# Choosing two experts inside the last slots of latent attention

### What does this kernel compute?

```python
def _L3_ffn_ref(x, gate_w, expert_bias, w1, b1, w2, b2, w3, b3, sw1, ...):
    xf = x.reshape(-1, Dv)
    logits = xf @ gate_w.T
    scores = jax.nn.sigmoid(logits)
    biased = logits + expert_bias[None, :]
    _, topk_idx = jax.lax.top_k(biased, TOP_K)             # TOP_K = 2, E = 16
    topk_w = jnp.take_along_axis(scores, topk_idx, axis=-1)
    topk_w = topk_w / (topk_w.sum(-1, keepdims=True) + 1e-10)
    gatew = (jax.nn.one_hot(topk_idx, E) * topk_w[..., None]).sum(1)
    for e in range(E):
        h = jax.nn.silu(xf @ w1[e].T + b1[e]) * (xf @ w3[e].T + b3[e])
        y = y + gatew[:, e:e + 1] * (h @ w2[e].T + b2[e])
...
x = x + s * g      # s = latent attention(xn), g = silu(experts(xn))
```

### What was edited?

The stage `route` is gone. Its VectorE chain is cut into four parts, which stand in the slots 64 to 67 of VectorE's program in latent attention, each behind what the slot held before. The sigmoid of the logits is computed as 1 / (1 + exp(-v)): the exponential on ScalarE in slot 66, the addition and the reciprocal on VectorE. The experts' weights are loaded by the same six transfers at the start of the attention stage, and GpSimd's two memsets stand ahead of its first decay multiplication.

```diff
-    SEMS = (92, 11, 24, 19, 53, 24, 3, 24)
+    SEMS = (92, 11, 24, 19, 53, 27, 24)
...
             def _(sp):
                 ready_next(sp)
+                for n in ("w1", "w3", "w2", "b1", "b3", "b2"):
+                    sp.dma_start(wts[n][:], d["x3_" + n]).then_inc(s_ld, 16)
+                sp.wait_ge(s_ld, ONE + 16 * 6)
...
                     if s % 4 == 1 and s >= 9:
                         projected((s - 9) // 4)
+                    if s == NS + 2:
+                        nc.scalar.activation(sg[:], by_tile, ACT.Exp, scale=-1.0).then_inc(s_sig, 1)
...
+                def first_choice():
+                    dve.wait_ge(s_v, ONE + B)
+                    ch.did(nc.vector.tensor_tensor(bi[:], by_tile, eb[:, None, :].broadcast_to([P, NT, NX]), ALU.add))
+                    ch.settle()
+                    first_largest(ch, bi[:], NX, rank, top[:], hot[:], tmp[:])
+
+                def second_choice():
+                    ch.did(nc.vector.scalar_tensor_tensor(out=bi[:], in0=hot[:], scalar=-3e38, in1=bi[:], op0=ALU.mult, op1=ALU.add))
+                    ch.settle()
+                    first_largest(ch, bi[:], NX, rank, top[:], hot2[:], tmp[:])
+
+                def sigmoids():
+                    ch.did(nc.vector.tensor_tensor(hot[:], hot[:], hot2[:], ALU.add))
+                    dve.wait_ge(s_sig, ONE + 1)
+                    ch.did(nc.vector.tensor_scalar(sg[:], sg[:], 1.0, None, ALU.add))
+                    ch.settle()
+                    ch.did(nc.vector.reciprocal(sg[:], sg[:]))
+                    ch.settle()
+                    ch.did(nc.vector.tensor_tensor(sg[:], sg[:], hot[:], ALU.mult))
+
+                def shares():
+                    ch.settle()
+                    ch.did(nc.vector.tensor_reduce(den[:], sg[:], AX.X, ALU.add))
+                    ch.settle()
+                    ch.did(nc.vector.tensor_scalar(den[:], den[:], 1e-10, None, ALU.add))
+                    ch.settle()
+                    ch.did(nc.vector.reciprocal(den[:], den[:]))
+                    ch.settle()
+                    nc.vector.tensor_tensor(gates[:, :, 0:NX], sg[:], over_experts(den), ALU.mult)
 
                 for s in range(SLOTS):
                     if 0 <= s - L < NS:
                         copy(s - L)
...
                     if 0 <= s - 1 < NS:
                         maximum(s - 1)
+                    if s == NS:
+                        first_choice()
+                    if s == NS + 1:
+                        second_choice()
+                    if s == NS + 2:
+                        sigmoids()
+                    if s == NS + 3:
+                        shares()
...
                 mask_keys(0)
+                nc.gpsimd.memset(gates[:, :, NX + 1:P], 0.0)
+                nc.gpsimd.memset(gates[:, :, NX], 1.0)
                 for s in range(NS):
...
-    def route(rlog, gates, wts):
-                nc.scalar.activation(sg[:], v, ACT.Sigmoid).then_inc(s_sig, 1)
...
-        latent_attention(rlog, wl)
+        latent_attention(rlog, wl, gates, wts)
-        route(rlog[:], gates, wts)
         experts_ffn(gates, wts)
```

More of the change, by code:

```diff
@@ L2020, in build, with latent_attention @@
     CLAMP = 10000.0
-    def latent_attention(rlog, wl):
+    def latent_attention(rlog, wl, gates, wts):
         own = ExitStack()
@@ L2041, in latent_attention @@
         s_t, s_ta, s_td, s_av, s_ri, s_on, s_wo, s_so = (sem("b_" + n) for n in ("t", "ta", "td", "av", "ri", "on", "wo", "so"))
+        top, tmp, den = (sb(own, "r_" + n, [P, NT]) for n in ("top", "tmp", "den"))
+        hot, hot2, sg, bi = (sb(own, "r_" + n, [P, NT, NX]) for n in ("hot", "hot2", "sg", "bi"))
+        s_ch, s_sig, s_ld = (sem("r_" + n) for n in ("ch", "sig", "ld"))
+        by_tile = rlog[:].rearrange("p (t e) -> p t e", e=NX)
         NS = 4 * B
@@ L2240, in normalise @@
                     nc.vector.tensor_tensor(oT[:, b % 2], ps[:, 6, 0:T], ri[:, b % 2], ALU.mult).then_inc(s_on, 1)
+                ch = Chain(dve, s_ch)
+                over_experts = lambda v: v[:, :, None].broadcast_to([P, NT, NX])
+                def first_choice():
[24 more added lines that the diff above has]
+                    nc.vector.tensor_tensor(gates[:, :, 0:NX], sg[:], over_experts(den), ALU.mult)
                 for s in range(SLOTS):
@@ L2268, in _ @@
                         mask_keys(s // 4 + 1)
-        own.close()
-    def route(rlog, gates, wts):
[L2273 to L2294, removed]
-                nc.scalar.activation(sg[:], v, ACT.Sigmoid).then_inc(s_sig, 1)
[L2297 to L2318, removed]
         own.close()
```

### What does the profiler show before the change?

One profiled execution on the slowest core, in us unless ns is written; L12 is line 12 of the kernel. 1 busy time (PEld: TensorE's weight loads), 2 busy tenths in 40 slices (PEclk: granted clock), 3 DMA queues, 4 the chain that ended last, 5 costly groups with the idle time before them and its releaser, 6 DMA issues. The chain is left out here.

```text
span 2034.4 us, 42494 instructions
## 1 busy us (share of the span) xinstructions
PE 1863.4 (92%) x17384; PEld 1333.7 (66%) x17397; DVE 1399.6 (69%) x2043; ACT 1215.3 (60%) x2386; POOL 791.1 (39%) x506
## 2 busy tenths in 40 slices
PE   7999999996998768799999999996799999969998
PEld 5888774444887557566767666664566666646665
DVE  3333346766998973587878787873799999955554
ACT  4434445675543675466767676664699999952222
POOL 2111115652000660034444444444788888830000
PEclk9999999997999998899999999997799999989999
DMA  3100000000000002000000000000000000015442
GB/s 84 31 26 23 23 15 1 1 1 0 1 1 10 1 1 65 14 2 2 1 2 2 1 2 2 2 2 1 1 2 2 2 2 2 1 42 127 95 95 58
DMA packets 34465, 37.90 MB, mean 19 GB/s; under 512 B 7680, under 2 KB 22688, under 8 KB 34272
## 3 DMA queue, kind: packets, MB, share of 16 engines
q1 hardware_dynamic: 34272, 35.17, 6.8%
HBM read 32.61 MB, written 2.56 MB: 17 GB/s over the span
## 5 line engine op out<-in xcount | busy, mean ns | idle before, releaser
L2265 POOL TENSOR_TENSOR b_lg<-b_lg,b_decay 128x2048 f32<-128x2048 f32 x64 | 291.0, 4547 | 51.1 <-DVE b_lg L2229 51.0
L1947 POOL TENSOR_TENSOR gl_AT<-gl_AT 128x768 f32<-128x768 f32 x64 | 130.2, 2034 | 298.6 <-DVE gl_AT L1892 298.6
L2192 ACT ACTIVATE b_lg<-b_lg,b_nm 128x256 f32<-128x256 f32 x512 | 217.5, 501 | 6.9 <-DVE b_nm L2234 6.9
L2229 DVE TENSOR_SCALAR b_lg<-ps 128x2048 f32<-128x2048 f32 x64 | 146.7, 2291 | 38.1 <-PE ps L2094 36.9
L2111 PE MATMUL ps<-eye,b_lg 128*128 128x128 f32 x1024 | 140.5, 281 | 14.5 <-ACT b_lg L2192 13.8
L2234 DVE TENSOR_REDUCE b_nm<-b_lg 128x8 f32<-128x2048 f32 x64 | 145.7, 2276 | 1.7 <-POOL b_lg L2265 1.5
L2111 PEld LDWEIGHTS ps<-eye,b_lg 128*128 128x128 f32 x1024 | 113.4, 143 | 47.8 <-ACT b_lg L2192 23.6
L232 DVE TENSOR_TENSOR_SCAN m_g<-m_du,m_a 128x1028 f32<-128x1028 f32 x64 | 140.9, 2275 | 2.8 <-ACT m_a L204 1.3
L171 PE MATMUL ps<-m_diag,m_g 128*128 128x128 f32 x1024 | 128.7, 286 | 14.3 <-DVE m_g L232 11.2
L171 PEld LDWEIGHTS ps<-m_diag,m_g 128*128 128x128 f32 x1024 | 123.0, 199 | 22.6 <-DVE m_g L232 21.2
L2430 ACT ACTIVATE x_a<-ps,x_b 128x512 f32<-128x512 f32 x72 | 49.5, 687 | 134.7 <-PE ps L2382 121.7
(11 more groups left out here) (387 smaller groups left out, 4612.5 us busy)
## 6 DMA issues: line engine op xcount, KB each, us to landing
x_gb<-gate_rows SPq DMA_DIRECT2D x14, 1024.0 KB, 9.6
l_w<-in_wl SPq DMA_DIRECT2D x12, 386.5 KB, 3.1
x_res<-in_x SPq DMA_DIRECT2D x8, 256.0 KB, 4.1
x_gb<-gate_rows SPq DMA_DIRECT2D x16, 128.0 KB, 2.9
out<-x_res SPq DMA_DIRECT2D x8, 256.0 KB, 2.3
x_w<-in_x_w SPq DMA_DIRECT2D x3, 576.0 KB, 4.6
l_spread<-kw_rows SPq DMA_DIRECT2D x12, 64.0 KB
l_spread<-kw_rows SPq DMA_DIRECT2D x12, 48.0 KB
```

Of the source, the lines that this page charges most:

```text
L1947: nc.gpsimd.tensor_tensor(A[:, 0], A[:, 0], A[:, 1], ALU.add).then_inc(s_sum, 1)
L2192: ins = nc.scalar.activation(lg[:, s % LG, k // 2, k % 2], lg[:, s % LG, k // 2, k % 2], ACT.Exp, bias=nm[:, s % LG, k:k + 1])
L2229: nc.vector.tensor_scalar(lg[:, s % LG].rearrange("p g t k -> p (g t k)"), ps[:, 0:4].rearrange("p g k -> p (g k)"), -CLAMP, CLAMP, ALU.ma ...
L2265: nc.gpsimd.tensor_tensor(lg[:, s % LG].rearrange("p g t k -> p g (t k)"), lg[:, s % LG].rearrange("p g t k -> p g (t k)"), decay[:].rearr ...
```

### How long did it take before?

| what | value |
|---|---|
| median of 3 runs | 2034.63 us (2034.5 to 2037.44) |
| the profiled execution's own time | 2036.2 us |
| its span in the trace | 2034.4 us |
| TensorE busy over the span | 92% |
| VectorE, ScalarE, GpSimd busy | 69%, 60%, 39% |
| 1800 to 1812 us: VectorE, TensorE, ScalarE busy | 1.41, 9.89, 6.70 us of 12.00 |
| 1812 to 1826 us: VectorE, TensorE, ScalarE busy | 11.58, 0.81, 2.29 us of 14.00 |
| 1836 to 1900 us: TensorE, VectorE busy | 64.00, 35.11 us of 64.00 |
| GpSimd idle before its first decay multiplication (1432.07) | 4.66 us |
| GpSimd's memsets of the gates in the stage `route` | 3.06 and 0.15 us |
| ScalarE's table load for the sigmoid | 1.28 us, from 1812.89 |

### What did the forecast say?

VectorE was taken as the bound, only where the change acts: 1816.6 + 0.2 waiting + 1.9 tail = 1818.7 instead of 1825.4, 6.7 us less, perhaps 0.3 more behind. Forecast 2027.7 us, 8 in 10 for 2024.9 to 2030.3.

### Faster or slower?

The kernel needs nearly the same time, 0.23% less.

| what | before | after |
|---|---|---|
| median, 8 runs each | 2037.03 us (2034.5 to 2038.58) | 2032.78 us (2029.65 to 2034.55) |
| span of the profiled execution | 2034.4 us | 2031.0 us |
| last maximum's end to the first transposition of the gates | 26.51 us | 22.26 us |

The ratio is 0.9977, with a 95% interval of 0.9967 to 0.9988: the kernel is faster by 4.25 us by the medians. The last line of the table is the piece of the trace that the change rebuilds (1798.88 to 1825.39 us before, 1799.08 to 1821.34 us after, with the start of TensorE's first product of the transposition as its end), and it is shorter by the same 4.25 us. That the two agree to the last digit is luck: the spans of the two profiled executions differ by 3.4 us, and runs of one kernel lie up to 5 us apart here.

What follows compares the result with a forecast made beforehand.

Steps and rivals of the forecast that it cites:

- the overlap: End of attention: the serial choice of experts on VectorE, 12.16 us while TensorE stands still, moves its start to 1798.88.
- the longer chain: Choice on VectorE: grows by one pass of 128x512, at most 0.7 us, and a reciprocal of 128x512, 3.35 us.
- The step that failed: Attention's last slots: first choice delays a copy from 1799.60 to about 1803.2; TensorE, ScalarE follow; at most 0.2 us waiting.
- VectorE's own work: After the last maximum: 12.2 + 0.7 + 3.4 us of choice and 1.4 us of copies, done at about 1816.6.
- The tail: From the last normalisation to the stage's end: 1.9 us, as before, so the experts start at 1818.7.
- the stage behind: The experts' stage after attention: moves unchanged, perhaps 0.3 us quicker where TensorE's idle stretch is shorter.
- The rival: Attention's 64 slots: memsets, loads or tiles' places add 0.12 us each, 7.7 in all, about 2035.6 us; no separate chance.

### Why was the prediction right in its direction and wrong in its size?

**The main cause of the measured gain.** The 12.2 us chain of the choice, for which TensorE stood still, now runs on VectorE while it would have idled in attention's last slots. With the whole choice moved behind the last normalisation, all else as changed, the piece from the last maximum to the first transposition of the gates took 28.62 us instead of 22.26 us, and 26.51 us before the change. So the overlap is worth 6.4 us. The longer chain costs 3.7 us of it (15.87 against 12.16 us), and the stage's border that went away gives 1.6 us back, as the choice no longer waits for the last projection. 6.4 - 3.7 + 1.6 is 4.3 us, against 4.25 us measured. The prediction had the overlap and the longer chain: it called VectorE the bound, moved the start of the chain to the last maximum, and priced the reciprocal of 128x512 at 3.35 us from two small ones; it took 3.35 us. The Trainium skill (VectorE: DVE Perf Modes, Walkthrough: the 8-slice pipeline in each mode) says that a reciprocal is an iterated divide, which repeats its step. The trace agrees in so far as a reciprocal is dear, 6.25 ns for a column against about 1.35 ns in a product of 128x512 (0.69 us).

**The step that failed.** After its last maximum VectorE still makes two copies of transposed pieces, which TensorE waits for. The prediction said that the first choice ahead of the first of them moves that copy to about 1803.2 us, that TensorE and ScalarE follow by about 3.5 us, and that this adds at most 0.2 us of waiting. The first two held: the copy began at 1803.33, and TensorE had idled 3.41 us. The waiting was 2.89 us, in two pieces:

- 1.59 us for the last copy. TensorE did not merely follow. After the idle time its granted clock was 0.57 of full in 1804 to 1808 us, and the weighing of one unit took 3.18 us (1805.04 to 1808.22) instead of 1.93 us before (1800.93 to 1802.86). So the last copy came 6.50 us behind the one before it instead of 5.49 us; a part of the 1.25 us was made up, as TensorE had stood idle for 0.45 us ahead of the next transposition before and no longer did. That is 1.01 us of the wait. The other 0.58 us are there at full clock too, where the prediction had 0.2 at most: with only one pass of the choice ahead of the first copy, the clock stayed at full and VectorE, with as much work between the two copies, waited 0.58 us. The Trainium skill (TensorE: Matmul & The Clock Gate, Part 1: The HAM clock gate) says that the clock has two levels and follows how busy the engine has been; this trace agrees, with 1.00 before the wait and 0.50 in 1805 to 1807 us behind it.
- 1.30 us for ScalarE's exponential of the logits, which stands behind three copies of the same late slot and ended at 1812.38, while VectorE was free at 1811.12. The prediction had no term for it. VectorE had one pass of the choice left between that slot's copy and the addition, while the exponential ended 2.55 us behind the start of the copy. With the exponential alone moved into ScalarE's idle time one slot earlier, the piece took 20.88 us, 1.38 less.

Both hang on the order on VectorE: with only one pass of the choice ahead of the first copy, the second choice behind the last copy and nothing else changed, the last copy waited 0.58 us, the exponential was through 2.3 us before it was asked for, and the piece took 19.94 us, 2.3 us less (1.01 + 1.30). The exponential still ended 2.55 us behind the start of the copy there, so its wait came from too little work behind the copy, and not from the held-up TensorE. The prediction's own figure for the changed kernel was 19.8 us. That this kernel comes so near is luck: its last copy waits 0.4 us longer and its tail is 0.5 us longer than forecast, and VectorE's own work 0.8 us shorter.

**The tail.** The prediction took 1.9 us from the last normalisation to the start of the experts, as before. It took 2.42 us (1818.92 to 1821.34), since TensorE was at its lower level again (it had stood idle for 4.58 us ahead of it, 1.41 us before the change) and the last projection lasted 1.22 instead of 0.71 us. The prediction also allowed for 0.3 us in the stage behind, from a shorter idle stretch. No run shows that gain: from the first transposition to the end it was 209.0 us before the change and 209.7 us after it, and 209.0 to 209.6 us in the six variants, one execution each.

**The sum.** Predicted from the last maximum to the gates: 19.8 us; measured 22.26 us, 2.46 more. The last copy gives 1.39, the exponential 1.30, the tail 0.52, together 3.21; VectorE's own work was 0.75 us less than forecast (16.95 against 17.7 us: the addition took 0.43 us where 0.7 was allowed for, and passes that don't depend on each other overlap by about 0.08 us, four times).

**The range.** The predicted 2027.7 us lies 5.1 us under the measured 2032.78. Of that, 2.7 us are gain that was not there (6.9 forecast, 4.25 measured), and 2.4 us are the level of the kernel before, 2034.63 us in its first 3 runs and 2037.03 us in 8. A range of 5.4 us around a level that was known from three runs, with a spread of 3 us, was too narrow: the level alone would have left the time just inside it, at 2030.1 us, and the missing gain just outside, at 2030.4 us.

**The rival.** The prediction's way to the other side, that memsets, loads or the tiles' new places would lengthen each of the 64 slots was wrong: GpSimd's idle time ahead of its first multiplication fell from 4.66 to 1.58 us and took the memsets up, and from that multiplication to the last maximum's end there were 366.81 us before and 366.86 us after.

**What was left.** Two things of the change's own cost stay in its time. The reciprocal: with the order put right and the sigmoid made on ScalarE as exp(-ln(1 + exp(-v))), the piece took 15.77 us, 4.2 us less than with the order alone, and the kernel 2024.66 us, a ratio of 0.9934 (0.9919 to 0.995) to the kernel before. The Trainium skill (ScalarE: Activation LUTs, Table sets: the hidden batching unit) says that one set holds both exponential and logarithm; the trace agrees, as the three activations follow each other with no table load among them. And the place of the last normalisation: put ahead of the choice's last four operations, with nothing else changed, it gave 1.8 us in its one trace (20.44 us).

### What carries over to other kernels?

Work moved into another engine's idle time is free only in the gaps, not ahead of an operation that others wait for: put it behind the short hand-over of its slot, and count what a held-up TensorE loses afterwards by its clock, which here was 1.25 us of slower products behind a wait of 3.4 us. For work moved together with an input from a third engine, look up where in that engine's program the input stands, and how much work is left for the waiting engine until it comes: here 1.3 us for the input against 0 with five more passes in between. And take the level of a kernel from as many runs as the range needs; three were not enough for a range of 5.4 us.

### What did the hardware show?

- The granted clock fell in the middle of work that was otherwise dense, after one wait of 3.41 us: it read 1.00 up to 1804 us, 0.50 from 1805 to 1807 and 1.00 again from 1808, with TensorE busy throughout 1805 to 1808 (eight products of 128x256 took 1.08 us at 1805.04 and 0.62 us at 1807.60).
- An idle time of nearly the same length ended at either level: ahead of the last projection TensorE idled 3.19 us with the exponential moved, and the four products took 1.22 us; with the order put right and no reciprocal it idled 3.15 us, and they took 0.71 us. From the length of one wait the level behind it could not be told here.
- Two VectorE operations that don't depend on each other overlap a little: the first pass of the choice started at 1798.99, while the maximum ahead of it ended at 1799.08.
